# A delta-rule kernel: who copies and expands the operands of two stages

### What does this kernel compute?

```python
def _delta_rule(q, k, v, beta):
    def step(S, inp):
        qt, kt, vt, bt = inp
        v_pred = jnp.einsum('bhk,bhkv->bhv', kt, S)
        delta = (vt - v_pred) * bt[..., None]
        S = S + kt[..., None] * delta[:, :, None, :]
        ot = jnp.einsum('bhk,bhkv->bhv', qt, S)
        return (S, ot)
...
def _L0_attn_ref(hidden_states, Wq, Wk, Wv, Wb, o_norm_weight, Wo):
...
    q = hidden_states @ Wq
    k = hidden_states @ Wk
    v = jax.nn.silu(hidden_states @ Wv)
...
    q, k = (l2n(q), l2n(k))
    q = q * dh ** (-0.5)
    beta = jax.nn.sigmoid(hidden_states @ Wb).transpose(0, 2, 1)
    o = _delta_rule(q, k, v, beta)
    o = o.transpose(0, 2, 1, 3)
    o = o * jax.lax.rsqrt(jnp.mean(o * o, axis=-1, keepdims=True) + EPS)
    o = o * o_norm_weight
    return o.reshape(b, l, d) @ Wo
```

### What does the change do?

In the scores stage the expansion of the keys moves from VectorE (one product of 128 x 256) to ScalarE (two scaled copies of 128 x 128, the scale being a column of `pair`), behind ScalarE's copy of `kq`. In the W and Y stage the copies of `mkv` into `mk` move from ScalarE to DMA transfers issued by SyncE, the expansion of the inverse moves from GpSimd to ScalarE, again as two scaled copies, behind the eviction of the chunk before, and GpSimd has no work left.

```diff
--- before.py
+++ after.py
@@ -531,14 +531,15 @@
                 act.activation(kq[:, u], kqt[:, ds(n, 1), :, :, :].rearrange("p o g s i -> p (o g) s i"),
                                ACT.Copy).then_inc(kq_ok, 1)
 
-            pipeline(act, NC_, 2, (0, copy_kq))
+            def expand_k(n, u):
+                for s in range(2):
+                    act.activation(kbd[:, u, :, s, :], kqt[:, ds(n, 1), :, 0, :].rearrange("p o g d -> p (o g) d"),
+                                   ACT.Identity, scale=st.c("pair")[:, s:s + 1]).then_inc(kbd_ok, 1)
+
+            pipeline(act, NC_, 2, (0, copy_kq), (0, expand_k))
 
         @block.vector
         def _(dve):
-            def expand_k(n, u):
-                dve.wait_ge(s_ps, n + 1)
-                expand(st, dve, kbd[:, u], kqt[:, ds(n, 1), :, 0, :].rearrange("p o g d -> p (o g) d"), kbd_ok)
-
             def take(n, u):
                 dve.wait_ge(s_ps, n + 3)
                 dve.tensor_tensor(att_c[:, :, :, ds(n, 1)].rearrange("p g j o -> p g (j o)"), p_s[u][:, :, 0:C],
@@ -547,7 +548,7 @@
                 dve.tensor_tensor(mkv[:, ds(n, 1), :, 0:C].rearrange("p o g i -> p (o g) i"), p_s[u][:, :, C:2 * C],
                                   st.c("mask_m").unsqueeze(1).to_broadcast([P, G, C]), ALU.mult).then_inc(m_out, 1)
 
-            pipeline(dve, NC_, 2, (0, expand_k), (1, take))
+            pipeline(dve, NC_, 2, (0, take))
 
         @block.tensor
         def _(pe):
@@ -555,7 +556,7 @@
             pe.sem_inc(m_out, 2)
 
             def scores(n, u):
-                pe.wait_ge(kbd_ok, n + 1)
+                pe.wait_ge(kbd_ok, 2 * n + 2)
                 pe.wait_ge(kq_ok, n + 1)
                 pe.wait_ge(m_out, n + 1)
                 pe.sem_inc(begun, 1)
@@ -667,8 +668,9 @@
 
     with ExitStack() as ctx:
         sb, ps, sem = opener(nc, ctx, "dw")
-        begun, tb_ok, mk_ok, w_ps, w_out, wv_out, wk_ok, x_ps, q_out, i_out = (
-            sem(n) for n in ("begun", "tb", "mk", "w_ps", "w_out", "wv_out", "wk", "x_ps", "q_out", "i_out"))
+        begun, tb_ok, w_ps, w_out, wv_out, wk_ok, x_ps, q_out, i_out = (
+            sem(n) for n in ("begun", "tb", "w_ps", "w_out", "wv_out", "wk", "x_ps", "q_out", "i_out"))
+        mk_ld = [sem(f"mk_loaded{i}") for i in range(4)]
         mk = sb("mk", [P, 4, G, C + 2 * DH])
         tbd = sb("tbd", [P, 2, G, 2, C])
         wkd = sb("wkd", [P, 2, G, 2, C])
@@ -678,24 +680,27 @@
 
         block = ctx.enter_context(nc.Block())
 
-        @block.gpsimd
-        def _(pool):
-            def expand_t(n, u):
-                pool.wait_ge(w_ps, n + 1)
-                expand(st, pool, tbd[:, u], att_c[:, :, :, ds(n, 1)].rearrange("p g j o -> p g (j o)"), tb_ok)
-
-            pipeline(pool, NC_, 2, (0, expand_t))
+        @block.sync
+        def _(sp):
+            sp.wait_ge(mkv_ld, 16 * HP * G)
+
+            def load(n, u):
+                sp.wait_ge(x_ps, n + 1)
+                sp.dma_start(mk[:, u], mkv[:, ds(n, 1), :, 0:C + 2 * DH].rearrange("p o g w -> p (o g) w")
+                             ).then_inc(mk_ld[u], 16)
+
+            pipeline(sp, NC_, 4, (0, load))
 
         @block.scalar
         def _(act):
             act.sem_inc(wk_ok, 2)
             act.sem_inc(wv_out, 1)
-            act.wait_ge(mkv_ld, 16 * HP * G)
-
-            def copy_mk(n, u):
-                act.wait_ge(x_ps, n + 1)
-                act.activation(mk[:, u], mkv[:, ds(n, 1), :, 0:C + 2 * DH].rearrange("p o g w -> p (o g) w"),
-                               ACT.Copy).then_inc(mk_ok, 1)
+
+            def expand_t(n, u):
+                act.wait_ge(w_ps, n + 1)
+                for s in range(2):
+                    act.activation(tbd[:, u % 2, :, s, :], att_c[:, :, :, ds(n, 1)].rearrange("p g j o -> p g (j o)"),
+                                   ACT.Identity, scale=st.c("pair")[:, s:s + 1]).then_inc(tb_ok, 1)
 
             def take_w(n, u):
                 act.wait_ge(w_ps, n + 3)
@@ -704,7 +709,7 @@
                 act.activation(mkv[:, ds(n, 1), :, C + DH:C + 2 * DH].rearrange("p o g v -> p (o g) v"),
                                p_w[:, :, DH:2 * DH], ACT.Copy).then_inc(wv_out, 1)
 
-            pipeline(act, NC_, 4, (0, copy_mk), (1, take_w))
+            pipeline(act, NC_, 4, (1, take_w), (0, expand_t))
 
         @block.vector
         def _(dve):
@@ -731,8 +736,8 @@
             pe.sem_inc(i_out, 1)
 
             def w_part(n, u):
-                pe.wait_ge(tb_ok, n + 1)
-                pe.wait_ge(mk_ok, n + 1)
+                pe.wait_ge(tb_ok, 2 * n + 2)
+                pe.wait_ge(mk_ld[u], 4 * (n - u) + 16)
                 pe.wait_ge(wv_out, n + 1)
                 pe.sem_inc(begun, 1)
                 for g, q in tiles():
```

### What does the profiler show before the change?

How to read it: one execution, slowest core, us unless ns; L and a number is a source line. 1 busy time by engine, 2 the same in 40 slices (tenths; PEclk the granted TensorE clock), 3 DMA queues, 4 the chain that set the end, 5 groups by cost and what they waited for, 6 DMA issues and landing times. The chain is left out here.

```text
span 1582.4 us, 51370 instructions
## 1 busy us (share of the span) xinstructions
PE 1253.3 (79%) x17285; PEld 908.1 (57%) x17286; DVE 836.9 (53%) x3034; ACT 566.8 (36%) x1483; POOL 616.9 (39%) x684
## 2 busy tenths in 40 slices
PE   4868357885548289999999992397999998499994
PEld 2557357874423067777777771165676665166653
DVE  3356846535890044554544443643666663565654
ACT  3513024334311033333333330342454544433333
POOL 0110124631377436656666662352111122234343
PEclk9955559988559689999999996597999999699997
DMA  2029900000139699999998766100000000200001
GB/s 84 0 98 62 173 3 7 1 0 18 51 131 247 183 270 249 235 231 234 234 235 175 109 99 163 50 0 1 2 2 2 2 2 2 80 1 0 0 0 54
DMA packets 120955, 138.19 MB, mean 87 GB/s; under 512 B 43680, under 2 KB 105504, under 8 KB 120608
## 3 DMA queue, kind: packets, MB, share of 16 engines
q1 hardware_dynamic: 59472, 77.17, 18.6%
q0 software_dynamic: 27648, 34.21, 13.3%
q10 hardware_dynamic: 33744, 25.63, 6.2%
HBM read 140.61 MB, written 56.12 MB: 124 GB/s over the span
## 5 line engine op out<-in xcount | busy, mean ns | idle before, releaser
L1373 POOL DMA_INDIRECT sum_dram<-ex_y,ex_idx x160 | 249.1, 1557 | 162.0 <-DVE ex_y L1492 70.8
L1433 PE MATMUL ex_p_gv<-ex_w,ex_xt 128*128 x640 | 217.3, 463 | 0.0
L1444 PE MATMUL ex_p_y<-ex_w,ex_ht 128*128 x640 | 164.1, 379 | 0.0
L1487 DVE TENSOR_TENSOR ex_h<-ex_sg,ex_p_gv 128x176 f32<-128x176 f32 x160 | 54.1, 338 | 176.5 <-ACT ex_sg L1466 176.5
L1444 PEld LDWEIGHTS ex_p_y<-ex_w,ex_ht 128*128 128x128 f32 x640 | 121.5, 190 | 41.5
L1433 PEld LDWEIGHTS ex_p_gv<-ex_w,ex_xt 128*128 128x128 f32 x640 | 109.9, 192 | 34.4 <-issue 0.8
L1812 ACT ACTIVATE at_pt<-at_p_r 128x1024 f32<-128x1024 f32 (+3 forms) x128 | 89.9, 703 | 99.9 <-PE at_p_r L1889 93.7
L1765 POOL TENSOR_SCALAR_AFFINE_SELECT at_pt<-at_pt 128x512 f32<-128x512 f32 x64 | 40.6, 634 | 215.8 <-ACT at_pt L1812 215.8
L1203 POOL DMA_INDIRECT xs_dram<-ro_rows,ro_posu x96 | 93.4, 973 | 48.8 <-issue 27.4
L1889 PE MATMUL at_p_r<-at_q,ad_kt 32*128 32x128 f32 x1280 | 107.2, 295 | 0.4 <-ACT at_pt L1812 0.2
L1471 ACT ACTIVATE ex_ht<-ex_p_h 128x256 f32<-128x256 f32 x160 | 61.3, 383 | 122.6 <-PE ex_p_h L1410 122.6
(11 more groups left out here) (268 smaller groups left out, 2617.1 us busy)
## 6 DMA issues: line engine op xcount, KB each, us to landing
ex_w<-in_w_x SPq DMA_DIRECT2D x160, 608.0 KB
ex_xs<-xs_dram ACTq DMA_DIRECT2D x160, 134.5 KB, 3.2
xs_dram<-zeros SPq DMA_DIRECT2D x65, 134.5 KB, 7.9
sum_dram<-zeros SPq DMA_DIRECT2D x8, 538.0 KB, 10.5
kvb_dram<-kvb SPq DMA_DIRECT2D x4, 1024.0 KB, 4.1
cb_more<-sum_dram SPq DMA_DIRECT2D x8, 512.0 KB
mkv<-kvb_dram SPq DMA_DIRECT2D x48, 64.0 KB, 6.4
sum_dram<-ex_y,ex_idx POOLq DMA_INDIRECT x160
```

The lines of the kernel that those rows point to most:

```text
L1373: pool.indirect_dma_start(sum_dram[k % NS], bass.IndirectOffsetOnAxis(idx[k % YB][:, 0:1], 0), y[k % YB][:, :], None, compute_op=ALU.add). ...
L1433: last = pe.matmul(p_gv[k % 2][:, 0:2 * FE], xt[:, k % 2, c, :], w_[:, ds(w, 1), c * 2 * FE:(c + 1) * 2 * FE].rearrange("p o f -> p (o f)" ...
L1444: last = pe.matmul(p_y[k % 2][:, 0:D], ht[:, k % 2, c, :], w_[:, ds(w, 1), own].rearrange("p o f -> p (o f)"), start=c == 0, stop=c == KF - 1)
```

### What were the times without the change?

| what | value |
|---|---|
| median of three runs | 1581.89 us |
| profiled execution, its own time | 1584.08 us |
| its span | 1582.4 us |
| PE, DVE, ACT, POOL busy, share of the span | 79%, 53%, 36%, 39% |
| scores stage | 119 to 160.5 us: PE 33.21 us busy, DVE 27.67, ACT 13.22, POOL 0; granted clock 0.50 |
| W and Y stage, first half | 201 to 238 us: PE 23.22 us busy, 1472 matmuls; granted clock 0.53 |
| W and Y stage, second half | 238 to 276 us: PE 30.02 us busy, 2624 matmuls; granted clock 1.00 |

### What happened to the run time?

Slower: a run takes 1.5% more time than it did.

The kernel after takes 1603.24 us (median of four runs, 1601.18 to 1604.7) against 1582.49 us before (four runs, 1579.91 to 1583.67), so it is 20.8 us slower. The quotient of these two medians is 1.0131; the ratio on record is 1.0148, 95% interval 1.0129 to 1.0166, and holds both. The forecast was 1577.8 us, faster.

A forecast was written before the change was run, and what follows sets the result against it. TensorE's path was taken to set the end, as barriers close both stages: 1581.9 - 5.5 (scores stage) + 1.5 (first transfers), W and Y otherwise 0, gave about 1578. Predicted 1577.8 us, 8 times in 10 between 1570 and 1585.

The forecast's parts named there:

- the path from w_part to w_part: W and Y stage: inverse's expansion waits for the eviction, some 0.95 us plus w_part's 0.74, again 1.7 us per chunk; gain 0.
- run 277: Not a run: W and Y stage, the last of ScalarE's four operations was taken to last 277 ns.
- the full clock: W and Y stage, fast part: a chunk takes 1.7 us, taken from 449 matmuls in 6 us before the change.
- The gain that was not there: Scores stage: ScalarE's chunk of 0.97 us fits under TensorE's 1.04, so 5.5 of 6.2 us of waits go.
- the first 30 us of the W and Y stage: Slow for TensorE's own idle time, not for operands (207 matmuls in 6 us, 449 later); no gain there.
- VectorE's expansion was to fall: W and Y stage: from 824 ns beside GpSimd to about 430, but this relief is eaten up: 0.
- the first transfers at the head of the stage: W and Y stage: they replace 0.5 us copies and cost about 1.5 us more.
- The named way to the other side: W and Y stage: a transfer takes 4.4 us, 20 chunks lose 10 us, end at 1588 us; slower overall 0.16.

### Why was the prediction wrong?

**The main cause.** In the W and Y stage the expansion of the inverse went from GpSimd, which did it while TensorE computed, to ScalarE behind the eviction of the chunk before. The eviction must wait for that chunk's w_part (the first 64 matmuls of a chunk), so the expansion waits for it too, though its own buffer had been free since the w_part before that one. From the end of one w_part to the start of the next the kernel now needs 1.44 us (0.05 until the eviction starts, 0.33 until the expansion behind it starts, 0.91 for its two scaled copies, 0.15 until TensorE starts), and a chunk takes 2.47 us where it took 1.71. The kernel took 1603.24 us against 1582.49. With nothing but ScalarE's two steps exchanged, expansion first and eviction second, it took 1584.65 us, 18.6 us less, and the ratio to the kernel before fell from 1.0148 to 1.0023 (1.0008 to 1.0038). So the order decides nearly all of the loss; what is left is about the later start of the stage's first matmuls, 1.4 us in the trace.

**The step that failed: the path from w_part to w_part.** The prediction saw that the expansion would wait for the eviction, and summed that path as 0.95 us, "again 1.7 us" for the chunk, so no loss. It let each of ScalarE's four operations hold up the next for 0.17 us and the last one run 277 ns, the duration of the eviction. The scaled copy took 510 ns, and the second one started not 0.17 us behind the first but 0.40 us: the pair takes 0.91 us and not the 0.45 us that was counted, and that is the difference between 1.44 and 0.95 us but for 0.03. With the expansion reading elements side by side in place of steps of 1 KB (the same elements in every chunk), it took 400 ns and the kernel 1591.31 us, ratio 1.0075 (1.0055 to 1.0095), so about half of the loss hangs on these 110 ns of each copy. The Trainium skill ("ScalarE: Activation LUTs", "What ACT_TABLE_LOAD costs") states 186 ns + 0.833 ns per element, and 93 ns more for each scale or bias that is a pointer to a column: as an estimate from that page 386 ns for 128 elements. The scores stage agrees with 386 ns, and the near source comes close with 400; the remaining 110 to 124 ns come with the far source.

**What the prediction left out: the clock.** The prediction counted on the full clock (2.4 GHz) for the fast part. In the timeline at the full clock w_part starts at 278.05 and then at 280.22 us, a chunk of 2.17 us (as in the three other chunks of the fast part that ran at it), and at the half clock (1.2 GHz), where a w_part takes 1.08 us and not 0.74, the chunk takes 2.52 us; the mean was 2.47 us at a granted clock of 0.63. Of the 0.76 us more per chunk, 2.17 - 1.71 = 0.46 are thus the path and 0.30 the clock, which fell in stretches in which TensorE idled 0.56 to 0.84 us ahead of each w_part. With ScalarE's two steps exchanged, or with GpSimd expanding again, where most chunks have no such wait, the clock was 1.00, and with the shorter expansion 0.95. The Trainium skill ("TensorE: Matmul & The Clock Gate", "A second HAM failure mode: psum-queue depth-cycling") tells of another kernel, of larger matmuls, in which short idle stretches between groups of matmuls make the clock swing between its two levels; the windows of 6 us here, at 0.50 to 0.78, agree.

**The gain that was not there: the scores stage.** There the expansion of the keys went from VectorE to ScalarE. The prediction took 5.5 us off the 6.2 us of waits for VectorE's expansion, since ScalarE's chunk would take 0.97 us, under TensorE's 1.04. It compared busy times and left out the hand-overs. From the release of the buffer ScalarE needs 0.2 us to start, 0.33 us until the copy lets the next operation in, 0.68 us for the two scaled copies of 386 ns each, and 0.2 us until TensorE starts. That is 1.4 us against the 1.04 us in which TensorE works on the other buffer. The wait of 0.44 us every two chunks became one of 0.41 us; TensorE's idle time in the stage went from 9.2 to 9.7 us.

**What was right.** Little gain or loss was to come in the first 30 us of the W and Y stage: from 214 to 220 us there were 207 matmuls before and 194 after, and by 232 us 1071 and 960. At the pace of before, the start 2.15 us later (205.05 us against 202.90 for the first w_part) is an estimated 80 of these 111. VectorE's expansion was to fall from 824 to about 430 ns; it fell to 425, and it brought little: even with the order mended a chunk took 1.68 us against 1.71. For the first transfers at the head of the stage 1.5 us were counted: from the stage's first operation to the first w_part it took 2.4 us against 1.0, so 1.4 us more. With the DMA copies as the only change in the stage it took 2.3 us, and with the copies made by ScalarE again, ahead of its own expansion, 1.5. With the DMA copies as the only change in that stage the kernel took 1581.82 us against 1579.27 for the kernel before run beside it, ratio 1.0014 (0.9995 to 1.0034).

**The named way to the other side was the wrong one.** It was a DMA copy that lands too late, at 1588 us. With the copies made by ScalarE again and no transfer in the stage, the kernel still took 1602.02 us, ratio 1.0135 (1.0106 to 1.0165).

### What carries over to other kernels?

Before work moves onto an engine that also evicts, write out the path from one group of matmuls to the next operation by operation, with the hand-over at each end, and put the work that depends on nothing recent ahead of the eviction: with the same operations in the other order the kernel took 1584.65 us in place of 1603.24. Take the duration of an operation from a row with the same source, stride and kind of scale, not from one with the same shape. Look at the clock as well: here the longer path was paid twice, 0.46 us of a chunk for the path itself and 0.30 us for the clock that fell with it.

### What did the runs show that was not expected?

- One scaled copy of 128 x 128 by ScalarE took 386 ns from keys in runs of 16 elements, 400 ns from elements side by side, and 510 ns from runs of 16 elements in steps of 1 KB, while an eviction of the same shape took 278 ns. Which part of the 510 ns is the stride and which something else about that tensor was not tried further.
- DMA copies of 192 KB per chunk ran beside the matmuls and made TensorE wait only once, for the first. With ScalarE's two steps exchanged they moved 116 GB/s over 30 us of the fast part, at a clock of 1.00.
- With GpSimd idle VectorE's product of 128 x 256 took 425 ns, with GpSimd expanding beside it 787 to 824 ns, yet this halving bought almost nothing: a chunk took 1.68 us with it and 1.71 without.
- The idle time of TensorE early in the stage, for which no trace here shows a cause, is there in all kernels; it stays open.
